# The last weighted sum of a graph network as a dense fp32 product, its matrix scattered beside earlier products

**Trace summary.** One profiled execution on the slowest core, in us unless ns is written; L12 is line 12 of the kernel. 1 busy time (PEld: TensorE's weight loads), 2 busy tenths in 40 slices (PEclk: granted clock), 3 DMA queues, 4 the chain that ended last, 5 costly groups with the idle time before them and its releaser, 6 DMA issues. The chain is left out here.

```text
span 7568.5 us, 73954 instructions
## 1 busy us (share of the span) xinstructions
PE 3960.1 (52%) x23572; PEld 2901.9 (38%) x23572; DVE 2141.7 (28%) x6010; ACT 613.8 (8%) x1373; POOL 3253.8 (43%) x3340
## 2 busy tenths in 40 slices
PE   0144444311111679969959979845655663333333
PEld 0022222100000457747637657545555553323233
DVE  4433333000000048840060030223333433222223
ACT  0000000000000020010100000122222220000000
POOL 3666666577777100000000000046666644666663
PEclk9966666555555789979969979877777776555565
DMA  9844544100000235435325445322222221111111
GB/s 388 330 159 158 172 152 139 35 9 9 5 9 9 89 107 200 173 127 199 130 89 198 164 139 203 122 86 90 85 89 88 89 70 49 46 46 47 46 46 43
DMA packets 308092, 838.90 MB, mean 111 GB/s; under 512 B 92925, under 2 KB 143000, under 8 KB 307720
## 3 DMA queue, kind: packets, MB, share of 16 engines
q1 hardware_dynamic: 166440, 563.85, 21.7%
q10 hardware_dynamic: 35040, 163.85, 6.0%
q0 software_dynamic: 106496, 109.69, 5.7%
HBM read 646.22 MB, written 190.90 MB: 111 GB/s over the span
## 5 line engine op out<-in xcount | busy, mean ns | idle before, releaser
L291 POOL DMA_INDIRECT PAN<-table,src_i x1664 | 1580.1, 950 | 3398.7 <-DMA table<-ST 2568.4
L365 PE MATMUL PS<-PAN,HH 125*128 125x375 bf16 (+1 forms) x10000 | 1879.6, 306 | 1101.3 <-issue 1065.2
L365 PEld LDWEIGHTS PS<-PAN,HH 125*128 125x128 bf16 x10000 | 987.1, 99 | 1598.4 <-issue 1205.5
L365 PE MATMUL PS<-PAN,XP 125*128 125x375 bf16 (+1 forms) x5000 | 1133.7, 305 | 362.1 <-issue 362.1
L491 POOL DMA_INDIRECT counts<-val_slot,idx_slot x832 | 811.1, 975 | 515.5 <-issue 271.7
L500 POOL DMA_INDIRECT turned<-firsts,src_f x832 | 860.5, 1034 | 314.6 <-issue 314.6
L312 PE MATMUL PS<-PAN 128*128 128x128 f32 x1664 | 379.5, 421 | 810.8 <-DMA PAN<-table,src_i 810.8
L365 PEld LDWEIGHTS PS<-PAN,XP 125*128 125x128 bf16 x5000 | 493.8, 99 | 609.4 <-issue 430.1
L312 PEld LDWEIGHTS PS<-PAN 128*128 128x128 f32 x1664 | 355.9, 325 | 834.5 <-issue 834.5
L1010 DVE BATCH_NORM_STATS2 stats<-BB x120 | 50.7, 475 | 1798.4 <-ACT BB L945 1797.7
L775 PE MATMUL PS<-PAN,BB 128*128 128x128 f32 x1664 | 360.5, 404 | 245.2 <-ACT BB L804 203.0
(11 more groups left out here) (209 smaller groups left out, 2621.6 us busy)
## 6 DMA issues: line engine op xcount, KB each, us to landing
PAN<-counts SPq DMA_DIRECT2D x300, 800.0 KB
counts<-SSB ACTq DMA_DIRECT2D x10, 8000.0 KB
turned<-SSB SPq DMA_DIRECT2D x50, 1600.0 KB
PAN<-counts ACTq DMA_DIRECT2D x100, 800.0 KB
PAN<-turned SPq DMA_DIRECT2D x100, 800.0 KB
BB<-key_rows SPq DMA_DIRECT2D x104, 575.5 KB
BB<-start_penalty SPq DMA_DIRECT2D x104, 512.0 KB
PAN<-table,src_i POOLq DMA_INDIRECT x1664
```

The source lines that it names most:

```text
L291: nc.gpsimd.indirect_dma_start(out=gbuf[g % 2][:, k, :], out_offset=None, in_=source, in_offset=bass.IndirectOffsetOnAxis(ap=src_i[:, t:t ...
L365: last = nc.tensor.matmul(dense_ps[b][h], xpart[part][0:TN, s * SUBJ + j, :], panel[u % NPAN][0:TN, j, lo:lo + w], start=(s == 0 and j == ...
```

**Timings so far.**

| | us |
|---|---|
| median of 3 runs | 7557.87 (7547.98 to 7559.62) |
| the profiled execution | 7570.21, its span 7568.5 |
| TensorE matmuls busy | 3960.1 (52%), 23572 of them |
| GpSimd busy | 3253.8 (43%) |
| VectorE busy | 2141.7 (28%) |
| ScalarE busy | 613.8 (8%) |
| DMA | 838.90 MB, mean 111 GB/s |

**Computes.**

```python
edge_index = jnp.stack([src, dst])
x = _layernorm(x + _L0_gnn_ref(x, edge_index, ...), axis=-1)   # three sums over neighbours
x = _layernorm(x + _L1_gnn_ref(x, edge_index, ...), axis=-1)   # a mean, over the turned edges
x = _layernorm(x + _L2_gnn_ref(x, edge_index, ...), axis=-1)   # a mean
x = _layernorm(x + _L3_gnn_ref(x, edge_attr_128, src, dst, edge_weight, ...), axis=-1)

# in _L3_gnn_ref
w = edge_weight_raw / jnp.maximum(wsum, EPS)[dst]
neigh = jax.ops.segment_max(feat[src] * w[:, None], dst, num_segments=N)
...
h = jax.nn.relu(rst)
msg2 = h[src] * w[:, None]
neigh2 = jax.ops.segment_sum(msg2, dst, num_segments=N) / jnp.maximum(deg, 1.0)[:, None]
out = jax.nn.relu(h @ W2_self + neigh2 @ W2_neigh + b2)
```

**Modification.** The sum becomes a dense product too: the share of each edge (its normalized weight, added up over equal edges) is scattered as fp32 into a zeroed matrix of 10 pieces of 16.4 MB. ScalarE's queue issues the zeroing in 50 slices from the first product's end on; VectorE works out the shares of 40, 36 and 28 groups beside the products of the third sum, the turned mean and the mean; GpSimd scatters them, each 16 scatters landing before the next 16. The product reads fp32 panels through three buffers and multiplies fp32 rows, kept on chip. Some loads at the start are also issued later, and the zeroing of the first matrix has one piece under way and not two.

```diff
+NWP = 3
+ZPARTS = 5
+ZEROS_AT = {"built": 5, "dense1": (1, 2) * 5, "taken1": 5, "dense2": (1, 0) * 5, "taken2": 10,
+            "dense3": (1, 0) * 5, "taken3": 5}
+WEIGH_AT = {2: (0,) + (5,) * 8 + (0,), 3: (4,) * 9 + (0,), 4: (6,) * 4 + (4,) + (0,) * 5}
...
+        def blank_slices(act, n):
...
+            for _ in range(n):
+                c, q = divmod(slices[0], ZPARTS)
+                act.dma_start(piece(shares, c)[:, q * 6400:(q + 1) * 6400], blank).then_inc(blanked[c], 16)
+                slices[0] += 1
...
+        def share_loads(act, n):
...
+                for row, to in ((key_rows[g:g + 1, 1:1 + KRS], KW[b][0]),
+                                (share_rows[0:1, g * GE + 1:g * GE + 1 + KRS], KW[b][1])):
+                    act.dma_start(to, bass.AP(row.tensor, row.offset, [[1, 128], [1, KRS]])).then_inc(kw_in[b], 16)
...
+        def pool_shares(pool):
+
+            need = pool.value_load(zneed_i[0:1, 0:1], min_val=1, max_val=NBLK)
+            for g in range(G):
+                if g and g % 2 == 0:
+                    pool.wait_ge(shares_out, 16 * GT * g)
+                pool.wait_ge(share_ready, g + 1)
+                pool.wait_ge(shares_blank, need)
...
+                for t in range(g * GT, (g + 1) * GT):
+                    nc.gpsimd.indirect_dma_start(
+                        out=shares_flat, out_offset=bass.IndirectOffsetOnAxis(ap=share_at[:, t:t + 1], axis=0),
+                        in_=share[:, t:t + 1], in_offset=None).then_inc(shares_out, 16)
...
+        def dve_shares(dve, n):
...
+                for k in range(GT):
+                    t = g * GT + k
+                    last = nc.vector.scalar_tensor_tensor(
+                        out=share_junk[k], in0=KW[b][0][:, k * 128:k * 128 + NEAR], scalar=share_key[:, t:t + 1],
+                        in1=KW[b][1][:, k * 128:k * 128 + NEAR], op0=ALU.is_equal, op1=ALU.mult,
+                        accum_out=share[:, t:t + 1])
...
+        def pe_weighted(pe):
+
+            rows_written(pe, 7)
+            for c in range(NBLK):
+                pe.wait_ge(lin_src, 5 * NBLK - 1 + c)
+                for p in range(NSUB):
+                    u = c * NSUB + p
+                    pe.wait_ge(wpanel_in[u % NWP], 16 * (u // NWP + 1))
+                    for j in range(SUBJ):
+                        for h, (lo, w) in enumerate(((0, HALF), (HALF, BLK - HALF))):
+                            last = nc.tensor.matmul(dense_ps[c % 2][h], h_rows[0:TN, p * SUBJ + j, :],
+                                                    wpanel[u % NWP][0:TN, j, lo:lo + w],
+                                                    start=(p == 0 and j == 0), stop=(p == NSUB - 1 and j == SUBJ - 1))
+                    last.then_inc(wpanel_used, 1)
...
-            either(pe, lambda: pe_sum(pe, 1), lambda: pe_general(pe, 6))
+            either(pe, lambda: pe_weighted(pe), lambda: pe_general(pe, 6))
...
+            sp.wait_ge(key_out, 16)
+            for b in range(2):
+                keys_in(0, b)
+            late_loads()
...
+                sp_first_wpanels(sp)
+                sp_keep_rows(sp, 6)
+                sp_wpanels(sp)
```

More of the change, by code:

```diff
@@ L55, in build_program @@
         turned_flat = turned.rearrange("c (e o) -> (c e) o", o=1)
+        shares = nc.dram_tensor("shares", [NBLK + 1, CPIECE], F32).ap()
+        shares_flat = shares.rearrange("c (e o) -> (c e) o", o=1)
+        blank = nc.dram_tensor("blank", [128, 6400], F32).ap()
+        share_rows = nc.dram_tensor("share_rows", [1, EP + 256], F32).ap()
         counts_flat = counts.rearrange("c (e o) -> (c e) o", o=1)
@@ L151, in build_program @@
         KR = [BB[:, b * KRW:b * KRW + KRS] for b in range(2)]
+        share_at = spare[:, :].bitcast(I32)
+        share = dst_f
+        KW = [[BB[:, (2 * b + j) * KRW:(2 * b + j) * KRW + KRS] for j in range(2)] for b in range(2)]
+        share_key = BB[:, 4 * KRW:4 * KRW + T]
+        share_junk = [BB[:, 4 * KRW + T + 128 * j:4 * KRW + T + 128 * (j + 1)].bitcast(BF16)[:, 0:NEAR]
+                      for j in range(3)] + [ST[0][:, j, :].bitcast(BF16)[:, 0:NEAR] for j in range(5)]
+        h_rows = HH[:, :].rearrange("p (j f) -> p j f", f=D)
+        wpanel = [w.rearrange("p (j d) -> p j d", j=SUBJ)
+                  for w in (XP2[:, :].bitcast(F32), PAN[:, 0:3200], PAN[:, 3200:6400])]
         turn_tmp = [BB[:, j * T:(j + 1) * T] for j in range(3)]
@@ L213, in build_program @@
         near_in = sem("near_in")
+        blank_out = sem("blank_out")
+        blanked = [sem(f"blanked{c}") for c in range(NBLK)]
+        shares_blank = sem("shares_blank")
+        share_rows_out = sem("share_rows_out")
+        kw_in = [sem(f"kw_in{b}") for b in range(2)]
+        kw_used = sem("kw_used")
+        share_ready = sem("share_ready")
+        shares_out = sem("shares_out")
+        wpanel_in = [sem(f"wpanel_in{u}") for u in range(NWP)]
+        wpanel_used = sem("wpanel_used")
         unit_chain = sem("unit_chain")
@@ L301, in gathered_value @@
             return i * (16 * GT) + 16 * GT * (1 + q * (G // 2))
[L303 to L320, removed]
         def piece(of, c):
@@ L395, in keep_dense, with shares_read, act_dense @@
             last.then_inc(dense_taken, 1)
[L397 to L401, removed]
+        slices, known_blank = [0], [0]
+        def blank_slices(act, n):
+            while known_blank[0] < slices[0] // ZPARTS:
+                act.wait_ge(blanked[known_blank[0]], 16 * ZPARTS)
+                act.sem_inc(shares_blank, 1)
+                known_blank[0] += 1
+            for _ in range(n):
+                c, q = divmod(slices[0], ZPARTS)
+                act.dma_start(piece(shares, c)[:, q * 6400:(q + 1) * 6400], blank).then_inc(blanked[c], 16)
+                slices[0] += 1
+        loads_begun = [0]
+        def share_loads(act, n):
+            for g in range(loads_begun[0], loads_begun[0] + n):
+                b = g % 2
+                if g > 1:
+                    act.wait_ge(kw_used, g - 1)
+                for row, to in ((key_rows[g:g + 1, 1:1 + KRS], KW[b][0]),
+                                (share_rows[0:1, g * GE + 1:g * GE + 1 + KRS], KW[b][1])):
+                    act.dma_start(to, bass.AP(row.tensor, row.offset, [[1, 128], [1, KRS]])).then_inc(kw_in[b], 16)
+            loads_begun[0] += n
+        def shares_read(stages):
+            return sum(sum(WEIGH_AT[m]) for m in stages)
+        def act_dense(act, n):
+            for c in range(NBLK):
+                keep_dense(act, n, c // 2, c % 2, False)
+                if n == 2 and c == 0:
+                    act.wait_ge(unit_rows, 1)
+                    act.dma_start(share_rows[0:1, 128:128 + EP].rearrange("o (g e) -> (o g) e", g=G),
+                                  unit_w).then_inc(share_rows_out, 16)
+                blank_slices(act, ZEROS_AT[f"dense{n}"][c])
+                if n == 2:
+                    if c == 1:
+                        act.wait_ge(share_rows_out, 16 * 3)
+                    share_loads(act, WEIGH_AT[2][c])
             act.wait_ge(dense_taken, NBLK * (n + 1) + 2)
-            if also is not None:
-                act.wait_ge(also, 1)
+            if n == 2:
+                act.wait_ge(kw_used, shares_read((2,)))
             act.sem_inc(lin_src, NBLK)
+            blank_slices(act, ZEROS_AT[f"taken{n}"])
         def zero_piece(act, c):
@@ L413, in act_zero @@
         def act_zero(act):
[L415 to L421, removed]
+            for c in range(NBLK):
+                act.wait_ge(zero_out[c % 2], 16 * (c // 2 + 1))
                 act.sem_inc(zeroed, 1)
+                if c + 1 < NBLK:
+                    zero_piece(act, c + 1)
         def act_build(act):
@@ L458, in act_build, with sp_build @@
             act.sem_inc(lin_src, NBLK)
-        def sp_build(sp):
+            act.wait_ge(blank_out, 16)
+            blank_slices(act, ZEROS_AT["built"])
+        def sp_build(sp, late_loads):
             def keys_in(i, b):
@@ L465, in keys_in @@
                 sp.dma_start(KR[b], bass.AP(row.tensor, row.offset, [[1, 128], [1, KRS]])).then_inc(kr_in[b], 16)
+            sp.wait_ge(key_out, 16)
+            for b in range(2):
+                keys_in(0, b)
+            late_loads()
+            sp.dma_start(blank.rearrange("p (m f) -> p m f", m=8),
+                         SSB[:, 0:800].unsqueeze(1).to_broadcast([128, 8, 800])).then_inc(blank_out, 16)
+            for at in (0, EP + 128):
+                sp.dma_start(share_rows[0:1, at:at + 128], SSB[0:1, 0:128]).then_inc(share_rows_out, 16)
             zeros = SSB[:, 0:800].bitcast(BF16).unsqueeze(1).to_broadcast([128, 4, 1600])
             with sp.Fori(0, NBLK) as c:
-                for r in range(5):
+                for r in range(1, 6):
                     for b in range(2):
                         keys_in(c * 5 + r, b)
-                    sp.dma_start(piece(turned, c)[:, r * 6400:(r + 1) * 6400].rearrange("p (m f) -> p m f", m=4),
```

(154 more changed lines are left out.)

42 lines of the change are left out of this document (25 added, 17 removed).

**Effect.** The edit cost 0.82% of the run time.

The changed kernel takes 7622.99 us, median of 9 runs (7596.46 to 7636.57), against 7555.82 us for the kernel before (10 runs): a ratio of 1.0082, 95% interval 1.0069 to 1.0094. It is slower, by 67 us, under one per cent, and not by the 232 us forecast. The profiled execution took 7614.25 us, its span 7612.6 us.

A forecast was written before the change was run, and what follows sets the result against it. The prediction took TensorE to bound the new product and scatters to stall the three dense products on the path: 7558 - 530 (sum) - 40 (loads) + 780 (scatters) + 20 (zeroing), about 7790 us, between 7300 and 8060.

The forecast's parts named there:

- The weighted sum runs ... some 1,064 us: Weighted sum at the end: from 6298.83 to 7363.06 us, bound by 832 gathers; replacing it gains about 530 us.
- By columns the product comes to about 535 us: Replacement of the weighted sum: 1,000 fp32 matmuls of 312.5 columns, bound by TensorE, about 535 us at full clock.
- 15 us lost, 52 times, 780 us: Three dense products beside the scatters: each cycle of 16 scatters, some 23 us, does only about 8 us of product work.
- The strongest way to the other side: Products beside scatters: a cycle costs 5 us, not 15, 260 us in all; kernel about 7270 us; chance of faster 0.25.
- may give another 40 us: Start of the kernel: rearranging the early loads and the zeroing may gain another 40 us.
- The traffic, put at 20 us: Beside the panels: zeroing another 164 MB, read and written in DRAM, may cost 20 us more.
- VectorE's new comparisons fit into its idle time: VectorE's added comparisons: claimed to fit into its idle time, with no term in the sum.

**Why the prediction was wrong in size and right in kind.**

The main cause of the outcome is shown: GpSimd's 832 scatters of 4 bytes per partition, issued in runs of 16, hold up TensorE's instructions in the three dense products beside them. These take 1,932 us with the scatters and 1,269 us with the scatters alone left out, and the kernel 7,623 and 6,943 us. Those 663 us, with 65 us that the rest of the new work costs four of the dense products, give back the 643 us that the dense product gains at the end, and the other stages' 41 us leave the profiled kernel 44 us behind.

- **"The weighted sum runs ... some 1,064 us", a gain of 530 us: the gain was sized too small.** The end was read from a listing of the chain that shows only its longest pieces. The line of the sum's own matmuls runs from 6316.8 to 7489.9 us: 1,173 us, and the gain was 643.
- **"By columns the product comes to about 535 us": right in the number, 530 us measured, by luck.** The row behind it, 16 matmuls of 128 columns in 3.51 us, was misread. An fp32 matmul leaves two records (the product's 1,000 matmuls leave 2,000), so those were 8 matmuls of 0.44 us and not 16 of 0.22; and they ran at a granted clock of 0.54, where the product had 1.00. The two slips, each of about a factor of two, cancel. That TensorE would bound the product held: its panels, 1,600 KB each, came at 312 GB/s, and TensorE was 100% busy.
- **"15 us lost, 52 times, 780 us": right in kind, sized too large.** Measured were 663 us, 12.8 us per run of 16 scatters. That it comes from the scatters and not from late panels held: with them, TensorE's matmuls waited 406 us in the three products for nothing that the profile shows, against 26 us for panels. Most of the other 257 us is longer busy time: TensorE's matmuls are busy 1,491 us in the three products and 1,242 us with the scatters left out. I put that down to the granted clock, 0.80 to 0.84 over these products and 0.97 to 1.00 without the scatters; in the stalls it falls to 0.50, and a single matmul of 375 columns takes 0.47 us where it took 0.32. This share is argued, and wasn't tried by itself.
- **"The strongest way to the other side", a kernel of 7,270 us if each landing let TensorE run on, had the right lever.** With runs of 16 it doesn't run on; with a wait for landing after every 4 or every 8 scatters it does, and the kernel took 7,167 and 7,045 us.
- **The early loads "may give another 40 us"**: the first product ended 11.5 us earlier (2689.2 for 2700.7 us). The 41 us of all other stages match the number by luck: 28 of them lie between the fifth product and the sum, and what gives them is open.
- **The traffic, put at 20 us, cost up to 65**: 30 us in the second product, which has the zeroing and no scatters, and 35 us in the three later ones, which have the zeroing, the loads of keys and shares and the comparisons, read from the run without scatters.
- **"VectorE's new comparisons fit into its idle time"** held within those 35 us: without the scatters the products take 1,269 us, comparisons and all, and took 1,234 before.

So the steps that failed are two sizes, the sum's length before (1,064 us taken, 1,173 measured) and the loss per run of 16 (15 us taken, 12.8 measured). The two errors, 113 us too little gained and 117 us too much lost, point the same way; less the 45 us that the traffic was put too low, they come to 185 us, where 167 lie between 7,790 and 7,623. The profiled kernels, from which the stages are read, lie 44 us apart and the medians 67, which takes up most of the rest. The step to blame first is the reading of a shortened listing as if it were whole.

The Trainium skill says in "SBUF — State Buffer", section "Who interferes with whom", that DMA never contends with a compute engine, and names VectorE alone as sharing ports with GpSimd. By that rule the three products would have kept the 1,269 us that they take without scatters, and the kernel would have come out faster; the runs disagree, since indirect transfers of 4 bytes per partition on GpSimd, writes or reads, cost the products 663 and 670 us. That passage of the Trainium skill is on ports of the memory on the chip, and no run here shows whether these are what is shared. On the pause after a run, the Trainium skill's page "DMA: Bandwidth & Descriptors", section "Anatomy of one DMA", puts a transfer's fixed cost at about 2.0 us, mostly the receipt; with DMA nearly full beside the products, the waits after every 4 scatters that the trace puts down to landing took 3.7 us on average (755.4 us over 203).

What inside the chip couples the engines stays open. The trace shows the pace of 1.40 us per instruction, the length of run that it needs, that it outlasts GpSimd's issuing and that VectorE's instructions are held as well. It does not show the shared part, nor why gathers of whole rows in runs of 24 leave TensorE alone.

**What to carry to other kernels.**

Indirect transfers of a few bytes per partition on GpSimd are not free for TensorE, even where DMA has room: look for "issue" idle time before dense matmuls while GpSimd is issuing, and count matmuls per 10 us. A wait for landing after every 4 transfers removed the stall here (5 us left), and after every 8 most of it (84 us left of 663). Waits lengthen GpSimd's own chain, though: its scatters ended at 5,343, 5,013 and 5,239 us with waits after 16, 8 and 4, and the work behind them starts later. So the best length is the longest that hardly stalls: of the four tried, the wait after every 8 gave the shortest kernel, 7,045 us, 0.93 of the kernel before. Take a stage's end from the view of its own line, never from a listing that leaves pieces out, and count what one matmul leaves in the records before pricing by them.

**What the runs showed of the hardware that was not expected.**

- In a long run of scatters of 2 or 4 bytes per partition TensorE starts one instruction, weight load or matmul, per 1.40 us, with DMA at 0.05 busy and 9 GB/s. It does so whether the scatters come every 1.40 us or every 1.26 us.
- The hold outlasts the issuing: after a run of 40 scatters TensorE's full pace came back 5.5 us after the last one's record ended.
- The hold needs a run. The loss in the three products, against no scatters at all, was 5 us with waits after every 4, 84 us after 8, 663 us after 16 and 884 us without waits. Per scatter that went out inside them (485, 659, 802 and 832) that is 0.01, 0.13, 0.83 and 1.06 us.
- Direction doesn't matter: 832 indirect reads of one fp32 value per partition stretched the products to 1,938 us, 832 scatters to 1,932. But gathers of rows of 512 bytes, in runs of 24, left TensorE its pace: 16 matmul records in 3.75 us, 21 us into a run.
- The stall costs twice, in idle time and in the granted clock, 0.50 to 0.53 in its windows of 10 us and 1.00 where the waits were short enough apart.
